# Paged attention keys: transposed on the chip, or stored feature-first and loaded page by page

## The diff under test

The key cache is laid out on input as one block per group and page: 128 features by 64 columns (two heads of 32 keys). SyncE reads the page numbers of a sequence from DRAM into registers and issues one transfer per page, 16 a sequence and 64 a round, each 128 partitions of 256 bytes, directly into the place that the score matmul reads; the new keys are copied into a 17th slot behind them. The key transposes and ScalarE's copies of them are gone. GpSimd gathers values alone, rows half as long, as many transfers as before. The scores of a pair are matmuls of 256 and 288 columns instead of 512 and 32, reading 32-column pieces of keys 64 columns apart. The freed PSUM bank becomes a second output bank, one for each half of a round's pairs.

```diff
+SLOTS = NPP + 1
+KCOLS = BT * SLOTS * GH * PSIZE
+VCOLS = BT * CH * GH * D
+FRONT = 8
...
-        kT_new = sb("kT_new", [P, GH, P])
-        kv = sb("kv", [P, BT, CH, 2 * GH * D])
-        kT = sb("kT", [P, 2, L])
+        cache = sb("cache", [P, KCOLS + VCOLS])
+        kT = cache[:, 0:KCOLS].rearrange("p (b j c) -> p b j c", b=BT, j=SLOTS)
+        vals = cache[:, KCOLS:KCOLS + VCOLS].rearrange("p (b c n) -> p b c n", b=BT, c=CH)
...
-        SC, PT, KT, O, MA, MB = 0, 2, 4, 5, 6, 7
+        PT, MA, MB = 2, 6, 7
+        O = (5, 4)
+        SC_AT = 512 - FRONT * PSIZE
...
+            def load_keys(g, i, batches=range(BT), used=None):
+
+                for b in batches:
+                    if used is not None:
+                        sp.wait_ge(s["s_psum"], used * PAIRS + GH * (b + 1))
+                        sp.sem_inc(s["sync_waits"], 1)
+                    _, pages = nc.values_load_multi_w_load_instructions(
+                        t["tbl"][bass.ds(i * BT + b, 1), :], engines=[mybir.EngineType.SP], min_val=0, max_val=PAGES - 1,
+                        skip_runtime_bounds_check_because="the block table names pages of the cache")
+                    for j in range(NPP):
+                        sp.dma_start(kT[:, b, j, :], t["kt"][bass.ds(g * PAGES + pages[j], 1)].rearrange("a d c -> (a d) c")
+                                     ).then_inc(s[f"k_in{b}"], 16)
+
+            load_keys(0, 0, (0, 1))
+            sp.wait_ge(s["w_lo_done"], 3 * HALVES)
+            load_keys(0, 0, (2, 3))
...
+            def load_round(m, i, before=None, store=True, load=True, landing=()):
 
 
                 sp.wait_ge(s["x_lo_done"], m)
@@ -219,12 +241,18 @@
                 if load:
                     load_stream(m - 2, i + (TILES - 2))
                 load_deltas(m - 1)
+                if before:
+                    load_keys(*before, (0,), m - 2)
                 for load_part, g, part in landing:
                     load_part(g, part)
+                if before:
+                    load_keys(*before, (1,), m - 2)
 
                 sp.wait_ge(s["multiplied"], 3 * m)
                 sp.sem_inc(s["sync_waits"], 1)
                 sp.dma_start(rope[:].rearrange("p f d -> p (f d)"), t["ropes"][:, bass.ds(i * (4 * D), 4 * D)]).then_inc(s["rope_in"], 16)
+                if before:
+                    load_keys(*before, (2, 3), m - 2)
                 load_values(m - 1)
...
-                load_round(i, i)
+                load_round(i, i, (0, i - 1))
...
-                        po.indirect_dma_start(out=kv[:, b, c, :], out_offset=None, in_=t["kv"],
+                        po.indirect_dma_start(out=vals[:, b, c, :], out_offset=None, in_=t["vc"],
                                               in_offset=bass.IndirectOffsetOnAxis(ap=rows_now[:, b, c:c + 1], axis=0)
-                                              ).then_inc(s[f"kv_in{b}"], 16)
+                                              ).then_inc(s[f"v_in{b}"], 16)
...
-                nc.scalar.copy(kT_new[:].rearrange("p h k -> p (h k)"), bank(MA, GH * P)).then_inc(s["kn_sb"], 1)
-
-            def keys(n, i):
-
-                act.wait_ge(s["kt_psum"], n * PAIRS + (i + 1))
-                nc.scalar.copy(kT[:, i % 2, :], bank(KT)).then_inc(s["kt_sb"], 1)
...
-            def keys(n, i):
-
-                b, h = divmod(i, GH)
-                if h == 0:
-                    pe.wait_ge(s[f"kv_in{b}"], (n + 1) * (16 * CH))
-                pe.wait_ge(s["kt_sb"], n * PAIRS + i)
-                for c in range(CH):
-                    ins = nc.tensor.transpose(bank(KT)[:, P * c:P * (c + 1)], kv[:, b, c, D * h:D * (h + 1)], ident[:])
-                ins.then_inc(s["kt_psum"], 1)
...
-            def values(n, j):
+            def values(n, j, first):
                 b, h = divmod(j, GH)
                 if j == 0:
                     pe.wait_ge(s["vnew_in"], (n + 1) * (16 * BT))
-                if j % HALF == 0:
-                    pe.wait_ge(s["o_sb"], 2 * n + j // HALF)
+                if h == 0:
+                    pe.wait_ge(s[f"v_in{b}"], (n + 1) * (16 * CH))
+                if j % HALF == 0 and not first:
+                    pe.wait_ge(s["o_sb"], 2 * n + (j // HALF - 1))
                 pe.wait_ge(s["pt_sb"], n * PAIRS + (j + 1))
                 for c in range(CH + 1):
-                    vals = kv[:, b, c, D * (GH + h):D * (GH + h + 1)] if c < CH else v_new[:, b, D * h:D * (h + 1)]
-                    ins = mm(bank(O)[:, D * (j % HALF):D * (j % HALF + 1)], pT[:, j % 2, P * c:P * (c + 1)], vals,
+                    v = (vals[:, b, c] if c < CH else v_new[:, b])[:, D * h:D * (h + 1)]
+                    ins = mm(bank(O[j // HALF])[:, D * (j % HALF):D * (j % HALF + 1)], pT[:, j % 2, P * c:P * (c + 1)], v,
                              start=(c == 0), stop=(c == CH))
...
-                        pe.wait_ge(s["kt_sb"], n * PAIRS + (i + 1))
+                        if h == 0:
+                            pe.wait_ge(s[f"k_in{b}"], (n + 1) * (16 * NPP))
                         pe.wait_ge(s["s_done"], n * PAIRS + i)
-                        mm(bank(SC), qT[:, h, b, :], kT[:, i % 2, :], start=True, stop=True)
-                        mm(bank(SC + 1, S), qT[:, h, b, :], kT_new[:, h, S * b:S * (b + 1)],
+                        keys = kT[:, b, :, PSIZE * h:PSIZE * (h + 1)]
+                        mm(psum[:, SC_AT:512].rearrange("p (j k) -> p j k", k=PSIZE), qT[:, h, b, :], keys[:, 0:FRONT], start=True, stop=True)
+                        mm(psum[:, 512:SC_AT + KEYS].rearrange("p (j k) -> p j k", k=PSIZE), qT[:, h, b, :], keys[:, FRONT:SLOTS],
                            start=True, stop=True).then_inc(s["s_psum"], 1)
...
-        "kv": np.concatenate([cache(L0_cond_k_cache), cache(L0_cond_v_cache)], axis=2).reshape(GROUPS * PAGES * PSIZE, -1),
+        "tbl": table,
+        "kt": np.asarray(L0_cond_k_cache).reshape(PAGES, PSIZE, GROUPS, GH, D).transpose(2, 0, 4, 3, 1).reshape(GROUPS * PAGES, D, GH * PSIZE),
+        "vc": np.asarray(L0_cond_v_cache).reshape(PAGES * PSIZE, GROUPS, GH * D).transpose(1, 0, 2).reshape(-1, GH * D),
```

More of the change, by code:

```diff
@@ L139, in bank @@
             return psum[:, 512 * b:512 * b + n]
-        SC, PT, KT, O, MA, MB = 0, 2, 4, 5, 6, 7
+        PT, MA, MB = 2, 6, 7
+        O = (5, 4)
+        SC_AT = 512 - FRONT * PSIZE
         names = """consts_in params_in big_in rows_ready tabs_in xt_in w_in w1_in w2_in wo_in vnew_in wq_loaded
             x_hi_done x_lo_done w_hi_done w_lo_done wo_hi_done wo_lo_done w_parts wo_parts ropes_made ropes_out rope_in stream_in acc_in acc_out x1_in ot_hi
-            pool_waits vector_waits sync_waits kv_in0 kv_in1 kv_in2 kv_in3 kv_used0 kv_used1 kv_used2 kv_used3 zeroed
+            pool_waits vector_waits sync_waits v_in0 v_in1 v_in2 v_in3 k_in0 k_in1 k_in2 k_in3 kv_used0 kv_used1 kv_used2 kv_used3 zeroed
             rows_now_in0 rows_now_in1 rows_now_in2 rows_now_in3 mix_in rows_v angles
-            kt_psum kt_sb s_psum s_done p_sb pt_psum pt_sb pv_done o_sb ot_psum ot_sb
+            s_psum s_done p_sb pt_psum pt_sb pv_done o_sb ot_psum ot_sb
             qt_psum qt_sb_a qt_sb_v kn_psum kn_sb proj_psum raw_a raw_v v_sb crossed multiplied
@@ L159, in build @@
         wo_stage = stage[:].rearrange("p (h n) -> p h n", h=QH // WO_PARTS)
-        w_stages = [w_stage, wq_in[:].bitcast(F32).rearrange("p (k n) -> p k n", k=KC), kv[:, 1]]
-        ropes = kv[:, BT // 2:BT].rearrange("p b c (f d) -> p (b c) f d", f=4)
-        x2T, x3, x3T, y = (kv[:, j] for j in range(4))
+        w_stages = [w_stage, wq_in[:].bitcast(F32).rearrange("p (k n) -> p k n", k=KC), cache[:, KCOLS // 2:KCOLS // 2 + KC * HID].rearrange("p (k n) -> p k n", k=KC)]
+        ropes = cache[:, KCOLS:KCOLS + VCOLS].rearrange("p (t f d) -> p t f d", t=TILES, f=4)
+        x2T, x3, x3T, y = (cache[:, WAVE * HID * j:WAVE * HID * (j + 1)].rearrange("p (t n) -> p t n", t=WAVE) for j in range(4))
         x2T = x2T.rearrange("p t (k n) -> p t k n", k=KC)
@@ L186, in _ @@
             sp.dma_start(cols[:], t["c_cols"]).then_inc(s["params_in"], 16)
-            sp.dma_start(kT[:, 0, 0:B * CH].bitcast(I32), t["tbl_rep"]).then_inc(s["params_in"], 16)
+            sp.dma_start(sc[:, 1, 0:B * CH].bitcast(I32), t["tbl_rep"]).then_inc(s["params_in"], 16)
             sp.dma_start(small[:, 0, :].bitcast(I32), t["len_rep"]).then_inc(s["params_in"], 16)
@@ L209, in _ @@
             sp.wait_ge(s["zeroed"], 2)
-            def load_round(m, i, store=True, load=True, landing=()):
+            def load_round(m, i, before=None, store=True, load=True, landing=()):
                 sp.wait_ge(s["x_lo_done"], m)
@@ L286, in _ @@
             load_stream(0, 0, True)
-            load_round(2, 2, store=False, load=False, landing=((load_output_weights, 0, 1),))
+            load_round(2, 2, (0, 1), store=False, load=False, landing=((load_output_weights, 0, 1),))
             with sp.Fori(3, TILES) as i:
-                load_round(i, i)
```

(45 more changed lines are left out.)

## What the kernel has to compute

```python
q = rope(rmsnorm(x @ Wq.T)); k = rope(rmsnorm(x @ Wk.T)); v = x @ Wv.T     # 32 query heads, 8 key heads, D = 128
kc = k_cache[block_table].reshape(32, 512, 8, 128)                         # 16 pages of 32 rows a sequence
vc = v_cache[block_table].reshape(32, 512, 8, 128)
scores = einsum('bqhd,bkhd->bhqk', q, concat(kc, k)) / sqrt(D)             # 512 cached + 32 new keys
probs = softmax(where(valid, scores, -1e30))
x = x + einsum('bhqk,bkhd->bqhd', probs, concat(vc, v)).reshape(32, 32, 4096) @ Wo.T
```

## Where the time went without the edit

| | before |
|---|---|
| time, median of 3 | 1481.15 us |
| profiled execution: span | 1477.4 us |
| TensorE busy | 1401.6 us (95%) |
| VectorE, ScalarE, GpSimd busy | 799.7, 766.7, 688.8 us |
| chain that ended last: TensorE | 72% |
| chain: the key transposes' line | 6% |
| key transposes, 1024 matmuls | 157.4 us busy, 276 ns each |
| scores of the 512 cached keys, 512 passes | 263.5 us busy, 596 ns each |
| ScalarE's key copies, 256 | 149.8 us busy, 585 ns each |
| gather, 512 indirect transfers | 134.38 MB, 30.0% of the 16 DMA engines |
| SyncE's queue | 103.50 MB, 20.2% of the 16 DMA engines |

### Its profile

The page is one execution under the profiler, slowest core; times in us unless marked ns, Lnnn a source line. Parts: engine busy times, 40 slices in busy tenths (PEclk is TensorE's granted clock), DMA queues, the critical chain, the costliest instruction groups (busy, mean ns, idle before and its releaser), DMA issues.

```text
span 1477.4 us, 27429 instructions
## 1 busy us (share of the span) xinstructions
PE 1401.6 (95%) x8626; PEld 1141.6 (77%) x8626; DVE 799.7 (54%) x1522; ACT 766.7 (52%) x1978; POOL 688.8 (47%) x721
## 2 busy tenths in 40 slices
PE   2799999999999999999999999999999999999798
PEld 1578888887878888887878887887887888888664
DVE  7665455556565554456565544556665455555322
ACT  2465555555565555455565554556665545555311
POOL 6355444445544444555444444554444455544400
PEclk9899999999999999999999999999999999999899
DMA  6654444466554444566554455545554555444411
GB/s 252 232 187 135 146 143 147 152 220 214 175 150 145 145 150 154 173 202 197 168 165 143 153 160 174 174 163 185 178 174 147 166 174 173 126 140 139 138 36 57
DMA packets 82920, 238.27 MB, mean 161 GB/s; under 512 B 14848, under 2 KB 19584, under 8 KB 77472
## 3 DMA queue, kind: packets, MB, share of 16 engines
q0 software_dynamic: 41216, 134.38, 30.0%
q1 hardware_dynamic: 41664, 103.50, 20.2%
HBM read 221.05 MB, written 14.68 MB: 160 GB/s over the span
## 4 chain that ended last, share of the span: by engine, by line
PE 72%; issue 7%; POOL 7%; ACT 5%; DMA 4%; DVE 2%; POOLq 0%; ACTq 0%; DVEq 0%
PE psum L931 11%; PE psum L948 11%; PE psum L918 7%; PE psum L885 6%; PE psum L875 6%; PE psum L873 6%; POOL kv_sb L373 6%; PE psum L874 6%; PE psum L980 4%; DMA kv_sb<-kv,rows_now_sb 4%; PE psum L982 4%; PE psum L981 4%; ACT qrope_sb L444 2%; PE psum L1024 2%; PE psum L949 2%
## 5 line engine op out<-in xcount | busy, mean ns | idle before, releaser
L373 POOL DMA_INDIRECT kv_sb<-kv,rows_now_sb x512 | 570.1, 1113 | 228.2 <-issue 123.7
L713 DVE CUSTOM_DVE_ANT_0 sc_sb<-psum,mask_sb 128x544 f32<-128x544 f32 x256 | 185.4, 724 | 296.8 <-PE psum L949 285.6
L481 ACT COPY pT_sb<-psum 128x640 f32<-128x640 f32 x256 | 177.7, 694 | 218.7 <-PE psum L918 216.8
L931 PE MATMUL psum<-kv_sb,pT_sb 128*128 128x128 f32 x2048 | 273.9, 277 | 1.6 <-ACT pT_sb L481 1.6
L948 PE MATMUL psum<-kT_sb,qT_sb 128*128 128x512 f32 x512 | 263.5, 596 | 9.0 <-DVE bias_sb L713 9.0
L460 ACT COPY kT_sb<-psum 128x512 f32<-128x512 f32 x256 | 149.8, 585 | 219.9 <-PE psum L885 211.6
L931 PEld LDWEIGHTS psum<-kv_sb,pT_sb 128*128 128x128 f32 x2048 | 249.0, 192 | 8.1 <-ACT pT_sb L481 8.1
L487 ACT ACTIVATE probs_sb<-sc_sb,bias_sb 128x544 f32<-128x544 f32 x256 | 193.2, 755 | 54.7 <-DVE bias_sb L713 54.5
L341 POOL TENSOR_SCALAR varr_sb<-ssq_sb 128x10 f32<-128x10 f32 x32 | 7.2, 225 | 454.1 <-ACT qrope_sb L444 454.1
L949 PEld LDWEIGHTS psum<-kT_new_sb,qT_sb 128*128 128x128 f32 x512 | 97.6, 191 | 122.9 <-issue 122.9
L918 PE MATMUL psum<-ident_sb,probs_sb 128*128 128x128 f32 x1280 | 189.6, 279 | 0.0
(11 more groups left out here) (118 smaller groups left out, 1951.7 us busy)
## 6 DMA issues: line engine op xcount, KB each, us to landing
wq_in_sb<-wq SPq DMA_DIRECT2D x32, 1024.0 KB, 6.6
stage_sb<-wqkv SPq DMA_DIRECT2D x10, 1024.0 KB, 6.0
x_in_sb<-xT SPq DMA_DIRECT2D x32, 256.0 KB, 3.3
kv_sb<-kv,rows_now_sb POOLq DMA_INDIRECT x512, 5.2
stage_sb<-wo SPq DMA_DIRECT2D x8, 1024.0 KB, 5.1
acc_sb<-stream SPq DMA_DIRECT2D x32, 256.0 KB, 3.1
stream<-acc_sb SPq DMA_DIRECT2D x32, 256.0 KB, 2.8
rope_sb<-ropes SPq DMA_DIRECT2D x31, 256.0 KB
```

Of the source, the lines that this page charges most:

```text
L373: po.indirect_dma_start(out=kv[:, b, c, :], out_offset=None, in_=t["kv"], in_offset=bass.IndirectOffsetOnAxis(ap=rows_now[:, b, c:c + 1], ...
L481: nc.scalar.copy(pT[:, j % 2, :], psum[:, 512 * PT:512 * PT + PCOLS]).then_inc(s["pt_sb"], 1)
L713: nc.vector.tensor_tensor_reduce(out=sc[:, i % 2, :], in0=psum[:, 512 * SC:512 * SC + KEYS], in1=mask[:, i // GH % 2, :], scale=-SCALE, sc ...
L931: ins = mm(bank(O)[:, D * (j % HALF):D * (j % HALF + 1)], pT[:, j % 2, P * c:P * (c + 1)], vals, start=(c == 0), stop=(c == CH))
```

## Forecast, written ahead of the run

The prediction took SyncE's issue as the bound: 44 us of issues, 5 to 10 us of page-number reads and small waits make about 50 us a round; 32 rounds plus 80 us give 1680 us, 8 in 10 between 1390 and 1850.

## On the chip

Slower: a run takes 35.2% more time than it did.

The changed kernel takes 1999.3 us (median of 4 runs, 1997.05 to 2012.13), the one before 1481.18 us in the same comparison: a ratio of 1.3518, 95% interval 1.3491 to 1.3545. It is 35% slower.

What follows compares the result with a forecast made beforehand.

Steps and rivals of the forecast that it cites:

- TensorE's work shrinks to about 38.5 us a round: TensorE, without key transposes and the 32-column score piece, would alone need about 38.5 us where a round took 42.2 us.
- the 130 us so computed: TensorE's saving: 110 us from key transposes, 20 us from the 32-column piece; perhaps 20 comes back as waits at round seams.
- SyncE becomes the bound: SyncE's in-order issue would bound a round at about 50 us, with TensorE waiting for keys.
- the sign: Direction of the whole kernel's time: slower 0.70, faster 0.28, within 0.2% 0.02.
- 73 issues at 0.6 us, 44 us a round: SyncE's queue: 64 key transfers and about 9 others a round, at 0.6 us each, take 44 us.
- The page numbers, 5 to 10 us a round: SyncE's reads of 64 page numbers from DRAM into registers, guessed to add 5 to 10 us a round.
- 32 equal rounds of 50 us, and 80 us of start and tail: Whole kernel: 32 x 50 = 1600 us, plus 80 us of start and tail, gives 1680 us.
- 256-byte packets are second to issue: DMA engines: packets of 256 bytes add load, taken to be second to SyncE's issue; no size given.

## Afterwards

### Why the prediction was wrong in size and right in kind

The main cause of the measured time: SyncE, which issues in order, needs 57.2 us in a plain round (one without a change of group) for its 64 key transfers, the reads of their page numbers and its other work, where a round took 42.0 us before. Of the 518 us that the kernel lost, the reads alone are 461. With both costs in place the kernel took 1999.3 us; with only the reads taken away 1537.8 us; with the transfers merged as well (one of 16 neighbouring pages a sequence) 1397.5 us. Both of the faster forms bring other pages than the table names, so they show what the costs are and are no replacement. With the transfers merged and the reads still made nothing was measured.

- "TensorE's work shrinks to about 38.5 us a round": right. With the transfers merged, plain rounds lasted 38.5 us. The scores as 256 + 288 columns took 0.92 us a pair instead of 1.00, the 0.08 us that was put on them (the reason given, a 32-column piece too short to hide a weight load, was not tried by itself), and the transposes' 0.43 us went. Of the 130 us so computed the kernel with merged transfers showed 82 (1479.3 to 1397.5 us in one comparison); the prediction had allowed 110. The six rounds at the three changes of group (two at each) together saved 2 us, where six plain rounds would have saved 21. Of the other 29 us, 20.5 lie at the seams of rounds, where waits of TensorE's transposes for the normalised outputs rose from 7.9 to 28.4 us; the rest is not accounted for.
- "SyncE becomes the bound": right, and the sign with it. The chain of waits lay 71% on its queue and 5% on TensorE.
- "73 issues at 0.6 us, 44 us a round": close in sum, in part by luck. Without the reads a plain round took 42.4 us. A register-addressed key transfer took only 0.51 us, 0.41 of it in three instructions, so 64 took 32.8 us; the other 9.6 us are the other issues and SyncE's waits, 2.7 us of them for the stream's store to land. The 0.6 us was read from a pair of issues with a satisfied wait between them, and from copies from SBUF to SBUF, which did take 0.62 us.
- "The page numbers, 5 to 10 us a round": too low; this is the step that failed. The 50 us a round left about 6 us for the reads beside the 44 us of issues. With the reads removed a plain round fell by 14.8 us (57.2 to 42.4) and the kernel by 461 us. Each sequence needs two reads one behind the other: the table's address, median 1.12 us, and 16 numbers, median 1.86 us, or 0.12 us a number. Four times both medians are 11.9 us, four times both means (1.40 and 1.96 us) 13.4 us, and SyncE issues nothing meanwhile. The Trainium skill, page "Runtime: NRT & Kernel Launch", section "Instruction fetch mechanics", puts the load of one register at about 200 ns. By that figure 64 numbers would be 12.8 us, an estimate. This trace does not bear the figure out, with 0.12 us for each number and 7.4 us for 64, and has four reads of the address, 4.5 us, on top.
- "32 equal rounds of 50 us, and 80 us of start and tail": too low by 319 us in all. The 28 plain distances between rounds were 57.2 us, 7.2 more, which is 202 us: the reads 8.8 above their 6, the rest of the round 1.6 below its 44. The three group changes were not priced: there SyncE also waits for weights to be split, with key transfers behind that wait, and the distance grew from 44.7 to 75.2 us, 25.2 above the 50, or 76 us. The last 41 us lie ahead of the first and behind the last distance (171 us, where 31 rounds of 50 left 130). The kernel before already had 167 us there, so this part could have been read from its trace.
- "256-byte packets are second to issue": right. In the kernel with merged transfers the DMA engines moved the same bytes in packets of that size, with SyncE's queue at 46.4% of them, and the time was 602 us below the changed kernel's. The lower granted TensorE clock, 0.849 on average, goes with TensorE's waits (it was 0.948 and 0.978 in the two faster forms): behind a wait of 16.9 us the projection's matmuls of 512 columns came 0.43 us apart at a granted clock of 0.50, the lower level of 1.2 GHz, and 0.23 us apart later, at 0.98, the level of 2.4 GHz. But SyncE's queue hardly waited for TensorE's work, so this did not set the time: a run of the changed kernel with a mean granted clock of 0.762 took 2012.1 us, 0.8% more than those at 0.85.
- The order in the queue was a rival left out of the prediction. Moving the new values' copies forward took TensorE's wait for them from 518.6 to 35.1 us and left the time at 2027.8 us. The transfer named in TensorE's longest wait was not where the time was lost; it was the last in a queue that was full.

### What to carry to other kernels

Before work is moved from a compute engine to transfers, add up what the issuing queue must do in a period: the number of issues times the distance from one start to the next, plus every read of an address, and compare it with the period; bytes and DMA engines can be far from full while the queue is. Sixteen small transfers and one strided transfer of the same packets differ by 15 issues, and here that, with the reads that the small ones need, was the difference between 35% slower and 5% faster; but the one strided transfer brings neighbouring pages, so it serves only a cache whose pages lie side by side. Page numbers that are read from DRAM on the issuing engine hold up its whole queue, 13 to 15 us a round here. With one transfer a sequence the queue would need about 27 us a round even with the reads (57.2 less 60 issues of 0.51 us, an estimate), less than TensorE's 38.5, so they should then fit beside TensorE's work; no run shows it. When an experiment keeps an instruction but takes away the use of its result, look in the trace for whether it still runs: with the transfers merged, the reads of page numbers, still written in the program, were gone from the trace.

### What the runs showed of the hardware that was not expected

- Reading 16 numbers from DRAM into SyncE's registers took 1.71 us at least, 1.86 us as a median and 6.66 us at most, behind a read of the table's address of 0.84, 1.12 and 3.48 us.
- A register-addressed transfer of 128 partitions x 256 bytes took 0.333 us to issue, as long as one of 1 MB before (0.34 us): the issue's length did not grow with the bytes. Sixteen in a row took 8.2 us, 0.51 us each.
- With merged key transfers, at changes of group, issues that otherwise take 0.35 to 0.6 us took 2.9 to 5.0 us, each within 4 us of the start of the issue of a merged key transfer of 2048 packets. In the kernel before, no issue took longer than 1.74 us, with the same loads of weights.
- With the key transfers merged, keys still in packets of 256 bytes, SyncE's transfers kept the 16 DMA engines 46.4% busy with 170.6 MB in 1392.5 us, while before 103.5 MB took 20.2% of 1477.4 us. That is 3.8 against 2.9 us of all 16 engines for each MB; in the changed kernel, 170.7 MB at 30.7% of 1999.1 us, it was 3.6.
